# Local attention: values weighed by unnormalised probabilities, sums divided out of the result, which is turned beside the next probabilities

## The chip, the cores and the metric

The kernel runs on one core of a Trainium2 chip. The metric is the device time of one execution in microseconds. The engines are TensorE (PE for its matmuls, PEld for its weight loads), VectorE (DVE), ScalarE (ACT), GpSimd (POOL) and SyncE (SP); they run their own instruction streams and meet only at semaphores.

## What is computed

The reference is a stack of four attention layers and four feed-forward layers on `x` of 8 x 256 x 128. The change touches one part alone, the local attention inside the first feed-forward layer, which runs twice (depth 2) with 8 heads of 64:

```
q = l2norm(q) * qs ; k = l2norm(k) * ksc ; q, k = rotary_xpos(q, k)
sim  = einsum('bhwid,bhwjd->bhwij', bq * 8, bk)
mask = (i < j) | (i > j + WINDOW) | (j == -1)        # WINDOW = 64
attn = softmax(where(mask, -max, sim))
out  = einsum('bhwij,bhwjd->bhwid', attn, bv)
x    = x + out @ wo
```

A query sees its own and the 64 keys before it, so of the 256 x 256 scores of a head only a band is needed.

## The kernel before

`local_phase` (L1637) is called once per depth. It walks over 8 batches x 4 pairs of heads = 32 units `u`, and inside a unit over two query tiles of 128 tokens. The order on every engine is written out by hand: each engine runs its own loop over slots `j`, and each stage of a unit or of a batch has a fixed offset to `j`. I call "slot j" the stretch that begins with the scores of unit j on TensorE.

In slot j TensorE does, in this order:

- L1699, `scores(j)`: eight matmul records into `pS`, which is not doubled, so they wait until VectorE has read the scores of j-1 (`topped`);
- in two slots of four L1731 (`MAKE`: queries and keys of one token tile of a later batch into `pG`), in the other two L1742 (`TURN`: normed queries and keys turned, eight transposes);
- L1754, six transposes of the probabilities of unit j-2 into `pT`; they wait for `normed`, and for both copies of j-3 out of `pT`;
- in two slots of four L1762 (`VALUE`), in the other two L1771 (`OUT`, the projection by `wo`);
- L1709, `weigh(j-3)`: values by turned probabilities. The stationary operand is `m.v` with 64 columns, the moving one `probT` with 128 columns; two heads go to the upper and the lower 64 rows of `pO` in turn, so `pO` holds the result already turned. It waits for `weighed_out`, the copy of the unit before out of `pO`.

VectorE in slot j: L1852 reciprocals of the sums of unit j-1 (after all four exponentials of j-1), L1858 copy of the second head's turned probabilities of j-3, L1868 four fused band-add and row-maximum operations on `pS` of unit j, then per-batch work: L1881, L1885, L1886 (rotation of one token tile, in two slots of four, followed in one of them by L1903 and L1905), L1897 (sums of squares, in the other two), L1912 (copy of turned queries out of `pG`, which TensorE's next TURN waits for), L1919 (projection added to `xn`).

ScalarE in slot j: L1793 copy of the first head's turned probabilities of j-3, L1800 copy of `pO` of j-4 into `oT`, L1805 four exponentials of unit j with their sums, then per-batch copies.

GpSimd in slot j: L1668 squares and L1674 join for a later batch, L1678 and L1680, which multiply the probabilities of unit j-1 by the reciprocals (a 128 x 256 and a 128 x 384 multiplication in place), and L1688 division by the norms.

The loop begins 13 slots ahead of the first scores and ends 8 behind the last. `MAKE` and the rotations end about slot 17; after it come a dozen slots with scores, transposes, weighing, the rest of TURN and VALUE, and OUT.

Of the kernel before, what the change touches and what calls it, by code (L numbers as in the profile page):

```python
# [10 lines left out]
ALU = mybir.AluOpType  # L11
# [106 lines left out]
class Memory:  # L118
# [114 lines left out]
    def hold_local(self, nc, ctx, tag):  # L233

        def sb(name, shape, dt=F32):
            return ctx.enter_context(nc.sbuf_tensor(f"{tag}_{name}", shape, dt))

        def ps(name, shape):
            return ctx.enter_context(nc.psum_tensor(f"{tag}_{name}", shape, F32))

        self.qT = sb("qT", [P, 2, CHUNKS_L0F, S])
        self.kT = sb("kT", [P, 2, CHUNKS_L0F, S])
        self.v = sb("v", [P, 3, QT, L0F_HEADS * WIDE])
        self.prob = sb("prob", [P, 3, 2, 3 * P])
        self.probT = sb("probT", [P, 2, 2, 3 * P])
        self.oT = sb("o_turned", [P, 2, CHUNKS_L0F, S])
        self.raw = sb("raw", [P, QT, 2, L0F_HEADS * WIDE])
        self.squares = sb("squares", [P, QT, 2 * L0F_HEADS * WIDE])
        self.norm = sb("norm", [P, QT, 2 * L0F_HEADS])
        self.inv_norm = sb("inv_norm", [P, QT, 2 * L0F_HEADS])  # L250
        self.top = sb("row_top", [P, 3, 2, QT])
        self.total = sb("row_total", [P, 3, 2, QT])
        self.inverse = sb("inverse", [P, 3, 2, QT])
        self.pS = ps("pS", [P, 2, 512])
        self.pT = ps("pT", [P, 2, 512])
        self.pO = ps("pO", [P, 512])
        self.pG = ps("pG", [P, 3, 512])
# [1342 lines left out]
class Bands:  # L1600
# [3 lines left out]
    def __init__(self, ph):  # L1604
        self.count = B * CHUNKS_L0F
        self.slots = range(-13, self.count + 8)
        self.blanked = ph.sem("blanked")
        self.made_qk, self.taken_raw = ph.sem("made_qk"), ph.sem("taken_raw")
        self.squared, self.rotated = ph.sem("squared"), ph.sem("rotated")
        self.summed, self.rooted = ph.sem("summed"), ph.sem("rooted")  # L1610
        self.bounded, self.inverted = ph.sem("bounded"), ph.sem("inverted")
        self.joined, self.divided = ph.sem("joined"), ph.sem("divided")
        self.turned_qk = ph.sem("turned_qk")
        self.taken_q, self.taken_k = ph.sem("taken_q"), ph.sem("taken_k")
        self.made_v, self.taken_v = ph.sem("made_v"), ph.sem("taken_v")
        self.scored, self.topped, self.exped = ph.sem("scored"), ph.sem("topped"), ph.sem("exped")
        self.reversed, self.normed = ph.sem("reversed"), ph.sem("normed")
        self.turned, self.first_copied, self.second_copied = (ph.sem(n) for n in ("turned", "first_copied", "second_copied"))
        self.weighed, self.weighed_out = ph.sem("weighed"), ph.sem("weighed_out")
        self.projected, self.added = ph.sem("projected"), ph.sem("added")  # L1620
# [16 lines left out]
def local_phase(nc, m, name, w, y, turn_cos, turn_sin, fetch=None):  # L1637
# [5 lines left out]
    with Phase(nc, name) as ph:  # L1643
# [15 lines left out]
        def _(pool):  # L1659
            pool.memset(m.prob[:, :, :, P:P + WIDE].rearrange("p u i n -> p (u i) n"), 0.0).then_inc(a.blanked, 1)  # L1660
            for j in a.slots:
# [8 lines left out]
                if at is not None:  # L1670
# [1 line left out]
                    pool.wait_ge(a.rotated, nth(b, t))  # L1672
                    here = rotating[b % 3][:, t]
                    pool.tensor_tensor(here, here, swapped[:, t], ALU.add).then_inc(a.joined, 1)  # L1674
                u = j - 1
                if a.is_pair(u):
                    pool.wait_ge(a.reversed, u + 1)
                    pool.tensor_tensor(prob(u)[:, :, first], prob(u)[:, :, first],  # L1678
                                       each(m.inverse[:, u % 3, :, 0], P), ALU.mult)
                    pool.tensor_tensor(prob(u)[:, :, second], prob(u)[:, :, second],  # L1680
                                       each(m.inverse[:, u % 3, :, 1], P + WIDE), ALU.mult).then_inc(a.normed, 1)
                at = a.tile_at(j, DIVIDE)
                if at is not None:
                    b, t = at
# [6 lines left out]
        def _(pe):  # L1691
# [10 lines left out]

            def weigh(u):
                b, c = a.where(u)
                for block, (t, chunk) in enumerate(((0, 0), (1, 0), (1, 1))):
                    for i in range(2):
                        rows = slice(i * WIDE, (i + 1) * WIDE)
                        head = (2 * c + i) * WIDE
                        last = pe.matmul(m.pO[rows, t * P:(t + 1) * P], m.v[:, b % 3, chunk, head:head + WIDE],  # L1709
                                         probT(u, i)[:, block * P:(block + 1) * P], start=chunk == 0, stop=chunk == t)  # L1710
                last.then_inc(a.weighed, 1)

            free_qk, free_v = (), None
# [1 line left out]
            for j in a.slots:  # L1715
# [28 lines left out]
                    last.then_inc(a.turned_qk, 1)  # L1744
                    free_qk = ((a.taken_q, nth(b, t)), (a.taken_k, nth(b, t)))
                u = j - 2
                if a.is_pair(u):
                    pe.wait_ge(a.normed, u + 1)
                    if u > 0:
                        pe.wait_ge(a.first_copied, u)  # L1750
                        pe.wait_ge(a.second_copied, u)
                    for i in range(2):
                        for block in range(3):
                            last = pe.transpose(m.pT[:, i, block * P:(block + 1) * P],  # L1754
                                                prob(u)[:, i, block * P:(block + 1) * P], m.k["ident"])
                    last.then_inc(a.turned, 1)
                at = a.tile_at(j, VALUE)
                if at is not None:
# [7 lines left out]
                if at is not None:  # L1766
                    b, t = at
                    pe.wait_ge(*free_v)
                    pe.wait_ge(a.weighed_out, CH * (b + 1))
                    for c in range(CH):  # L1770
                        last = pe.matmul(bankv[:, 0:C], m.oT[:, b % 2, c, t * P:(t + 1) * P],  # L1771
                                         w["wo"][:, c * C:(c + 1) * C], start=c == 0, stop=c == CH - 1)
                    last.then_inc(a.projected, 1)
                    free_v = (a.added, nth(b, t))
# [11 lines left out]
        def _(act):  # L1786
            for j in a.slots:
                u = j - 3
                if a.is_pair(u):
# [1 line left out]
                    if u >= 2:  # L1791
                        act.wait_ge(a.weighed, u - 1)
                    act.activation(probT(u, 0), m.pT[:, 0, 0:3 * P], ACT.Copy).then_inc(a.first_copied, 1)  # L1793
                u = j - 4
                if a.is_pair(u):
                    b, c = a.where(u)
                    act.wait_ge(a.weighed, u + 1)
                    if b >= 2:
                        act.wait_ge(a.projected, QT * (b - 1))
                    act.activation(m.oT[:, b % 2, c, :], m.pO[:, 0:S], ACT.Copy).then_inc(a.weighed_out, 1)  # L1800
                if a.is_pair(j):
                    for t, part in enumerate((first, second)):
                        for i in range(2):
# [43 lines left out]
        def _(dve):  # L1847
            for j in a.slots:
                u = j - 1
                if a.is_pair(u):  # L1850
                    dve.wait_ge(a.exped, 4 * (u + 1))
                    dve.reciprocal(m.inverse[:, u % 3, :, :], m.total[:, u % 3, :, :]).then_inc(a.reversed, 1)  # L1852
                u = j - 3
                if a.is_pair(u):
                    dve.wait_ge(a.turned, u + 1)
                    if u >= 2:
                        dve.wait_ge(a.weighed, u - 1)
                    dve.tensor_copy(probT(u, 1), m.pT[:, 1, 0:3 * P]).then_inc(a.second_copied, 1)  # L1858
                if a.is_pair(j):
                    dve.wait_ge(a.scored, j + 1)  # L1860
                    if j == 0:
# [1238 lines left out]
```

## Time and profile before

| | |
|---|---|
| median of 3 runs | 2636.2 us (2625.6 to 2642.3) |
| profiled execution, own time | 2634.3 us |
| its span | 2632.4 us |
| PE busy / PEld busy | 2032.3 (77%) / 1262.8 (48%) |
| DVE busy / ACT busy / POOL busy | 1511.9 (57%) / 1217.9 (46%) / 1113.7 (42%) |
| first local attention, scores begin at / last projection is added at | 313.1 us / 477.4 us |
| second local attention, the same | 589.8 us / 754.4 us |

Matmuls overlap one another, so a busy PE is not a PE at its peak: how long a group of matmuls holds the engine is read from its start to the start of the next group, not from the sum of its durations. A duration behind DVE or POOL includes time in which the instruction was held inside the engine.

### The profile page before, as it was taken

The numbers are of one execution on the slowest core, as the hardware profiler recorded it, in microseconds if no ns is written. First come the engines' busy times: TensorE is split into PE (matmuls) and PEld (weight loads), VectorE is DVE, ScalarE is ACT, GpSimd is POOL, SyncE is SP. The second block draws the span as 40 slices with busy tenths as digits, with TensorE's granted clock in tenths as the row PEclk, the third lists the DMA queues.
The fourth block names the chain that finished last, engine by engine and source line by source line (L and its number), as shares of the span: only waits on it lengthen the run. The fifth ranks groups of instructions, "written<-read, shape, count | busy, mean of one in ns | idle before, by whom it ended". The sixth has DMA issues, their size and how long they took to land. (4 is left out here: it accounts for less than half of the span.)

```text
span 2632.4 us, 41990 instructions
## 1 busy us (share of the span) xinstructions
PE 2032.3 (77%) x14361; PEld 1262.8 (48%) x14361; DVE 1511.9 (57%) x3598; ACT 1217.9 (46%) x2857; POOL 1113.7 (42%) x1094
## 2 busy tenths in 40 slices
PE   3892579757874888769689859499999999559737
PEld 1442257525652223347467635256666666435425
DVE  5667786468755777534465434455555555567533
ACT  1562377336752467523234313266666666414412
POOL 2320696058811333143210044176767676335222
PEclk7896799878987799879789769699999999869958
DMA  5630000030001433012110012300000000034102
GB/s 143 86 42 0 7 1 1 1 97 1 2 1 20 111 46 47 2 48 55 55 55 1 1 66 67 114 1 1 1 1 1 1 1 1 1 37 51 15 26 61
DMA packets 80029, 83.65 MB, mean 32 GB/s; under 512 B 13985, under 2 KB 75169, under 8 KB 78913
## 3 DMA queue, kind: packets, MB, share of 16 engines
q1 hardware_dynamic: 67568, 59.76, 11.6%
q0 software_dynamic: 10528, 20.44, 2.3%
q8 instruction: 121, 1.98, 0.3%
q10 hardware_dynamic: 1728, 0.79, 0.3%
q14 instruction: 84, 0.68, 0.1%
HBM read 42.33 MB, written 19.05 MB: 23 GB/s over the span
## 5 line engine op out<-in xcount | busy, mean ns | idle before, releaser
L2307 POOL TENSOR_SCALAR L3x_prob<-L3x_prob,L3x_inverse 128x512 f32<-128x512 f32 x256 | 395.6, 1563 | 170.1 <-DVE L3x_inverse L2468 170.1
L2391 ACT ACTIVATE L3x_prob<-L3x_prob,L3x_row_top 128x512 f32<-128x512 f32 x256 | 181.9, 711 | 77.5 <-DVE L3x_row_top L2443 77.5
L2443 DVE CUSTOM_DVE_ANT_0 L3x_prob<-L3x_pS,L3x_mask_now 128x512 f32<-128x512 f32 x256 | 161.6, 687 | 84.4 <-PE L3x_pS L2315 84.4
L922 DVE TENSOR_REDUCE L1x_row_top<-L1x_pS 128x2 f32<-128x1024 f32 x128 | 155.0, 1222 | 57.6 <-PE L1x_pS L737 57.0
L866 ACT ACTIVATE L1x_prob_by_key<-L1x_pX 128x512 f32<-128x512 f32 x256 | 146.0, 597 | 85.6 <-PE L1x_pX L744 82.1
L2328 PEld LDWEIGHTS L3x_pT<-const,L3x_prob 128*128 128x128 f32 x1024 | 114.6, 141 | 51.4 <-issue 48.3
L2328 PE MATMUL L3x_pT<-const,L3x_prob 128*128 128x128 f32 x1024 | 134.9, 275 | 2.2 <-ACT L3x_probT L2398 2.2
L1805 ACT ACTIVATE L0f_prob<-L0f_prob,L0f_row_top 128x128 f32<-128x128 f32 (+1 forms) x256 | 106.5, 417 | 63.7 <-DVE L0f_row_top L1868 63.6
L2315 PE MATMUL L3x_pS<-L3x_kT,L3x_qT 64*128 64x512 f32 x512 | 128.3, 620 | 0.0
L2361 PE MATMUL L3x_pO<-L3x_probT,L3x_v 128*64 128x256 f32 x1024 | 124.6, 385 | 1.7 <-ACT L3x_probT L2398 1.7
L2450 DVE COPY L3x_probT<-L3x_pT 128x512 f32<-128x512 f32 x128 | 88.5, 691 | 60.3 <-PE L3x_pT L2328 60.0
L744 PE MATMUL L1x_pX<-L1x_query_stack,L1x_key_stack 53*128 53x256 bf16 x512 | 97.0, 283 | 13.4 <-DMA L1x_key_stack<-key_mask 9.5
L737 PE MATMUL L1x_pS<-L1x_key_stack,L1x_query_stack 51*128 51x512 bf16 x256 | 98.0, 426 | 10.9 <-DMA L1x_key_stack<-key_mask 8.2
L922 DVE TENSOR_REDUCE L0x_row_top<-L0x_pS 128x2 f32<-128x1024 f32 x64 | 78.0, 1222 | 44.2 <-PE L0x_pS L737 43.5
L2361 PEld LDWEIGHTS L3x_pO<-L3x_probT,L3x_v 128*64 128x64 f32 x1024 | 68.2, 136 | 72.0 <-issue 41.7
L2801 ACT ACTIVATE L3f_prob_by_key<-L3f_pX 128x512 f32<-128x512 f32 x96 | 53.8, 595 | 105.2 <-PE L3f_pX L2675 102.7
L541 PE MATMUL W_pS<-const,xn 128*128 128x128 f32 x112 | 25.4, 421 | 99.0 <-DVE xn L429 99.0
L2398 ACT ACTIVATE L3x_probT<-L3x_pT 128x512 f32<-128x512 f32 x128 | 75.5, 590 | 52.0 <-PE L3x_pT L2328 51.9
L866 ACT ACTIVATE L0x_prob_by_key<-L0x_pX 128x512 f32<-128x512 f32 x128 | 73.2, 596 | 56.9 <-PE L0x_pX L744 56.3
L1731 PE MATMUL L0f_pG<-fw,hT 128*128 128x512 f32 x128 | 78.1, 741 | 26.9 <-ACT L0f_squares L1821 17.4
L1868 DVE CUSTOM_DVE_ANT_0 L0f_prob<-L0f_pS,fw 128x128 f32<-128x128 f32 (+1 forms) x256 | 67.3, 318 | 45.2 <-PE L0f_pS L1699 45.2
L752 PE MATMUL L1x_pO<-L1x_prob_by_key,L1x_value_ones 128*9 128x256 f32 x1024 | 83.7, 403 | 1.1 <-ACT xn L860 1.1
(520 smaller groups left out, 5294.5 us busy)
## 6 DMA issues: line engine op xcount, KB each, us to landing
L0x_key_stack<-xw SPq DMA_DIRECT2D x48, 128.0 KB
L1x_key_stack<-xw SPq DMA_DIRECT2D x96, 64.0 KB
L3f_stacks<-L3f_qk_part SPq DMA_DIRECT2D x96, 64.0 KB
fw<-in_f_L3f SPq DMA_DIRECT2D x1, 4483.5 KB, 13.5
fw<-in_f_L1f POOLq DMA_DIRECT2D x1, 4359.0 KB
fw<-in_f_L0f POOLq DMA_DIRECT2D x1, 3890.0 KB
fw<-in_f_L2f SPq DMA_DIRECT2D x1, 3460.0 KB, 11.1
L0x_query_stack<-xw SPq DMA_DIRECT2D x42, 64.0 KB
```

Of the source, the lines that this page charges most:

```text
L737: return pe.matmul(m.pS[:, j % 2, t * SK:(t + 1) * SK], m.qS[at:at + rows, b % 3, a.chunk(h), t * P:(t + 1) * P], m.kS[at:at + rows, b % 3 ...
L744: return pe.matmul(m.pX[:, c // 2, c % 2 * S:(c % 2 + 1) * S], m.kS[at:at + rows, b % 3, a.chunk(h), c * P:(c + 1) * P], m.qS[at:at + rows ...
L866: act.activation(m.prob[:, n % 8, 2 * half:2 * half + 2, :], m.pX[:, half, :].rearrange("p (c n) -> p c n", n=S), ACT.Exp).then_inc(a.expe ...
L922: dve.tensor_reduce(m.top[:, g % 3, at:at + 2], m.pS[:, j % 2, :].rearrange("p (t k) -> p t k", k=SK), AX_X, ALU.max, negate=True).then_in ...
L1805: act.activation(prob(j)[:, i, part], prob(j)[:, i, part], ACT.Exp, scale=-1.0, bias=m.top[:, j % 3, i, t:t + 1], accum_out=m.total[:, j % ...
L2307: pool.tensor_scalar(prob(u, h, t), prob(u, h, t), m.inverse[:, u % 2, h, t:t + 1], None, ALU.mult).then_inc(a.normed, 1)
L2315: last = pe.matmul(m.pS[:, 2 * t + h, :], m.qT[at:at + WIDE, u % 3, t * P:(t + 1) * P], m.kT[at:at + WIDE, u % 3, :], start=True, stop=True)
L2328: last = pe.transpose(m.pT[:, half, (c * QT + t) * P:(c * QT + t + 1) * P], prob(u, h, t)[:, at:at + P], m.k["ident"])
L2361: last = pe.matmul(m.pO[at:at + WIDE, 0:S], m.v[:, p % 5, t, at:at + WIDE], probT(p, h)[:, t, :], start=t == 0, stop=t == KT - 1)
L2391: act.activation(prob(u, h, t), prob(u, h, t), ACT.Exp, scale=-1.0, bias=m.top[:, u % 2, h, t:t + 1], accum_out=m.total[:, u % 2, h, t:t + ...
L2443: dve.tensor_tensor_reduce(prob(u, h, t), m.pS[:, 2 * t + h, :], m.mask_now[:, b % 2, :], -1.0, 3.0e38, ALU.add, ALU.min, accum_out=m.top[ ...
L2450: dve.tensor_copy(probT(u, h)[:, 2:4, :], turned_half(1)).then_inc(a.high_copied, 1)
```

## The change

Four things are edited, all in the local attention.

1. GpSimd no longer multiplies the probabilities by the reciprocals (L1678 and L1680 go, and the semaphore `normed` with them). Transposes of unit j-2 wait for the exponentials of that unit instead.
2. `weigh` exchanges its operands: the turned probabilities (128 x 128) are stationary now, the values (64 columns) move. The result lies in `pO` untransposed, with queries on partitions. There are as many matmuls as before, and the heads are in the outer loop.
3. VectorE copies `pO` to a new tile `o_pair` and multiplies it by the reciprocals in the same instruction.
4. TensorE turns the two 128 x 128 tiles of `o_pair` of unit j-4 behind the six transposes of unit j-2, into the unused quarter of each `pT` bank; ScalarE copies one of them to `oT`, VectorE the other. ScalarE's 128 x 256 copy of `pO` goes.

```diff
@@ hold_local
-        self.inverse = sb("inverse", [P, 3, 2, QT])
+        self.inverse = sb("inverse", [P, 4, 2, QT])
+        self.o_pair = sb("o_pair", [P, 2, QT, P])
@@ local_phase, gpsimd
-                u = j - 1
-                if a.is_pair(u):
-                    pool.wait_ge(a.reversed, u + 1)
-                    pool.tensor_tensor(prob(u)[:, :, first], prob(u)[:, :, first],
-                                       each(m.inverse[:, u % 3, :, 0], P), ALU.mult)
-                    pool.tensor_tensor(prob(u)[:, :, second], prob(u)[:, :, second],
-                                       each(m.inverse[:, u % 3, :, 1], P + WIDE), ALU.mult).then_inc(a.normed, 1)
@@ tensor, weigh(u)
-                for block, (t, chunk) in enumerate(((0, 0), (1, 0), (1, 1))):
-                    for i in range(2):
-                        rows = slice(i * WIDE, (i + 1) * WIDE)
+                for i in range(2):
+                    for block, (t, chunk) in enumerate(((0, 0), (1, 0), (1, 1))):
                         head = (2 * c + i) * WIDE
-                        last = pe.matmul(m.pO[rows, t * P:(t + 1) * P], m.v[:, b % 3, chunk, head:head + WIDE],
-                                         probT(u, i)[:, block * P:(block + 1) * P], start=chunk == 0, stop=chunk == t)
+                        last = pe.matmul(m.pO[:, t * P + i * WIDE:t * P + (i + 1) * WIDE],
+                                         probT(u, i)[:, block * P:(block + 1) * P], m.v[:, b % 3, chunk, head:head + WIDE],
+                                         start=chunk == 0, stop=chunk == t)
@@ tensor, slot j
                 u = j - 2
-                if a.is_pair(u):
-                    pe.wait_ge(a.normed, u + 1)
+                if a.is_pair(u) or a.is_pair(u - 2):
                     if u > 0:
-                        pe.wait_ge(a.first_copied, u)
-                        pe.wait_ge(a.second_copied, u)
+                        pe.wait_ge(a.first_copied, min(u, a.count))
+                        pe.wait_ge(a.second_copied, min(u, a.count))
+                    if u > 2:
+                        pe.wait_ge(a.o_first_copied, u - 2)
+                        pe.wait_ge(a.o_second_copied, u - 2)
+                    if a.is_pair(u):
+                        pe.wait_ge(a.exped, 4 * (u + 1))
...
+                    if a.is_pair(u - 2):
+                        pe.wait_ge(a.weighed_out, u - 1)
+                        for t in range(QT):
+                            last = pe.transpose(m.pT[:, t, 3 * P:4 * P], m.o_pair[:, u % 2, t, :], m.k["ident"])
                     last.then_inc(a.turned, 1)
@@ scalar, slot j
-                u = j - 4
-                if a.is_pair(u):
-                    b, c = a.where(u)
-                    act.wait_ge(a.weighed, u + 1)
+                if a.is_pair(u - 2):
+                    b, c = a.where(u - 2)
+                    act.wait_ge(a.turned, u + 1)
...
-                    act.activation(m.oT[:, b % 2, c, :], m.pO[:, 0:S], ACT.Copy).then_inc(a.weighed_out, 1)
+                    act.activation(m.oT[:, b % 2, c, 0:P], m.pT[:, 0, 3 * P:4 * P], ACT.Copy).then_inc(a.o_first_copied, 1)
@@ vector, slot j, behind the copy of probT
+                if a.is_pair(u - 2):
...
+                    dve.tensor_copy(m.oT[:, b % 2, c, P:S], m.pT[:, 1, 3 * P:4 * P]).then_inc(a.o_second_copied, 1)
+                u = j - 4
+                if a.is_pair(u):
+                    dve.wait_ge(a.weighed, u + 1)
+                    dve.wait_ge(a.reversed, u + 1)
+                    if u >= 2:
+                        dve.wait_ge(a.turned, u + 1)
+                    dve.tensor_tensor(m.o_pair[:, u % 2, :, :].rearrange("p t (i d) -> p t i d", d=WIDE),
+                                      m.pO[:, 0:S].rearrange("p (t i d) -> p t i d", i=2, d=WIDE),
+                                      each(m.inverse[:, u % 4, :, :].rearrange("p i t -> p t i"), WIDE),
+                                      ALU.mult).then_inc(a.weighed_out, 1)
```

On TensorE a steady slot with MAKE and OUT stands like this in the kernel before (`pS` scores, `pG` made and projected, `pT` turned, `pO` weighed):

```order
L1699 MATMUL L0f_pS<-L0f_kT,L0f_qT 128x128 x2
L1699 MATMUL L0f_pS<-L0f_kT,L0f_qT 128x192 x2
L1731 MATMUL L0f_pG<-fw,hT 128x512 x2
L1754 MATMUL L0f_pT<-const,L0f_prob 128x128 x6
L1771 MATMUL L0f_pG<-fw,L0f_o_turned 128x128 x4
L1709 MATMUL L0f_pO<-L0f_probT,L0f_v 64x128 x6
```

The same slot of TensorE in the changed kernel:

```order
L1694 MATMUL L0f_pS<-L0f_kT,L0f_qT 128x128 x2
L1694 MATMUL L0f_pS<-L0f_kT,L0f_qT 128x192 x2
L1726 MATMUL L0f_pG<-fw,hT 128x512 x2
L1753 MATMUL L0f_pT<-const,L0f_prob 128x128 x6
L1758 MATMUL L0f_pT<-const,L0f_o_pair 128x128 x2
L1775 MATMUL L0f_pG<-fw,L0f_o_turned 128x128 x4
L1703 MATMUL L0f_pO<-L0f_v,L0f_probT 128x64 x6
```

Two transposes have come in behind the six, and the six weighing matmuls write 128 x 64 instead of 64 x 128.

On VectorE the head of a steady slot, up to the first row maximum, is this in the kernel before, with the end of the slot ahead of it:

```order
L1897 TENSOR_REDUCE L0f_norm<-L0f_squares 128x16
L1912 COPY L0f_qT<-L0f_pG 128x4x128
L1852 RECIPROCAL L0f_inverse<-L0f_row_total 128x4
L1858 COPY L0f_probT<-L0f_pT 128x384
L1868 ISA L0f_prob,L0f_row_top<-L0f_pS,fw 128x128
```

And in the changed kernel:

```order
L1916 TENSOR_REDUCE L0f_norm<-L0f_squares 128x16
L1931 COPY L0f_qT<-L0f_pG 128x4x128
L1855 RECIPROCAL L0f_inverse<-L0f_row_total 128x4
L1861 COPY L0f_probT<-L0f_pT 128x384
L1867 COPY L0f_o_turned<-L0f_pT 128x128
L1874 TENSOR_TENSOR L0f_o_pair<-L0f_pO,L0f_inverse 128x256
L1887 ISA L0f_prob,L0f_row_top<-L0f_pS,fw 128x128
```

Two instructions stand between the copy of the turned probabilities and the row maxima of the next unit.

## Rows read from the trace of the kernel before

**Rows 1.** Stretch, length, busy us of PE, PEld, DVE, ACT, POOL; clock, DMA share, GB/s
```profile
313.00:464.00 151.00, 127.91 (x1029) 91.19 (x1030) 116.51 (x385) 112.60 (x369) 119.97 (x92) 0.94 0.00 1
330.00:410.00 80.00, 66.56 (x502) 45.99 (x502) 68.36 (x188) 58.74 (x182) 72.68 (x50) 0.94 0.00 1
428.80:463.60 34.80, 34.21 (x336) 26.34 (x334) 20.14 (x107) 28.16 (x106) 17.46 (x22) 1.00 0.01 1
705.80:740.60 34.80, 34.21 (x337) 26.31 (x334) 20.51 (x108) 29.11 (x111) 17.61 (x22) 1.00 0.01 2
```

**Rows 2.** Waits of PE from 313 to 464: us in total, times, longest
```profile
PE L0f_pG L1742 <- DVE L0f_qT L1912: 12.5, 5, 4.4
PE L0f_pT L1754 <- POOL L0f_prob L1680: 4.0, 3, 2.2
```

**Rows 3.** Timeline of PE in the first tail: start, length, group, idle before
```profile
440.25 0.82 PE L1699 MATMUL L0f_pS<-L0f_kT,L0f_qT 64*128 64x128 f32 x8
441.00 0.87 PE L1754 MATMUL L0f_pT<-const,L0f_prob 128*128 128x128 f32 x6
441.71 1.06 PE L1771 MATMUL L0f_pG<-fw,L0f_o_turned 128*128 128x128 f32 x8
442.70 0.88 PE L1709 MATMUL L0f_pO<-L0f_probT,L0f_v 128*64 128x128 f32 x12
443.51 0.82 PE L1699 MATMUL L0f_pS<-L0f_kT,L0f_qT 64*128 64x128 f32 x8
```

**Rows 4.** Timeline of PE, steady part: scores of units 4, 14, 16, and one wait
```profile
332.65 0.82 PE L1699 MATMUL L0f_pS<-L0f_kT,L0f_qT 64*128 64x128 f32 x8
...
387.86 0.82 PE L1699 MATMUL L0f_pS<-L0f_kT,L0f_qT 64*128 64x128 f32 x8
393.09 1.97 PE L1742 MATMUL L0f_pG<-const,o 128*128 128x128 f32 x8 [4.42 <-DVE L0f_qT L1912]
...
403.43 0.82 PE L1699 MATMUL L0f_pS<-L0f_kT,L0f_qT 64*128 64x128 f32 x8
```

**Rows 5.** Timeline of DVE in the same stretch
```profile
386.16 1.22 DVE L1881 TENSOR_TENSOR h<-L0f_raw,xw 128x1024 f32<-128x1024 f32 x1
387.31 2.38 DVE L1885 TENSOR_TENSOR key_mask<-L0f_raw,xw 128x512 f32<-128x512 f32 x1
389.61 2.82 DVE L1886 TENSOR_TENSOR key_mask<-L0f_raw,xw 128x512 f32<-128x512 f32 x1
392.36 0.68 DVE L1912 COPY L0f_qT<-L0f_pG 128x512 f32<-128x512 f32 x1
```

**Rows 6.** Timeline of POOL in the same stretch
```profile
386.26 2.88 POOL L1688 TENSOR_TENSOR sel<-sel,L0f_inv_norm 128x1024 f32<-128x1024 f32 x1
389.11 2.78 POOL L1674 TENSOR_TENSOR h<-h,key_mask 128x1024 f32<-128x1024 f32 x1
```

**Rows 7.** Timeline of PE, another layer: many weight loads of 128 columns, 16 moving
```profile
1402.87 1.93 PE L2147 MATMUL L2x_pO<-L2x_v,L2x_probT 128*128 128x16 f32 x16
1404.73 0.70 PE L2095 MATMUL L2x_pS<-L2x_kT,L2x_q_block 64*128 64x512 f32 x2
```

**Rows 8.** Instructions of single lines: count, duration ns min/median/max, first and last start
```profile
L1885 DVE TENSOR_TENSOR key_mask<-L0f_raw,xw x10: 677/1098/2383, 317.2 to 411.5; 128x512 f32<-128x512 f32 x10
L1919 DVE TENSOR_TENSOR xn<-xn,L0f_pG x32: 227/287/290, 360.6 to 754.4; 128x128 f32<-128x128 f32 x32
```

**Rows 9.** Groups of the first attention: busy us, mean ns, idle before
```profile
L1885 DVE TENSOR_TENSOR key_mask<-L0f_raw,xw 128x512 f32<-128x512 f32 x10 | 12.9, 1292 | 0.0
L1678 POOL TENSOR_TENSOR L0f_prob<-L0f_prob,L0f_inverse 128x256 f32<-128x256 f32 x32 | 25.4, 795 | 23.6 <-DVE L0f_inverse L1852 23.6
L1680 POOL TENSOR_TENSOR L0f_prob<-L0f_prob,L0f_inverse 128x384 f32<-128x384 f32 x32 | 30.1, 940 | 0.0
L1858 DVE COPY L0f_probT<-L0f_pT 128x384 f32<-128x384 f32 x32 | 17.1, 535 | 1.6 <-PE L0f_pT L1754 1.5
L1800 ACT ACTIVATE L0f_o_turned<-L0f_pO 128x256 f32<-128x256 f32 x32 | 12.2, 381 | 5.2 <-PE L0f_pO L1709 4.9
```

## What I expected before the run

> **What bounds the kernel now.** I read first the busy time by stretch, because the change lives in two stretches of 2632 us. In the first attention, 313 to 464 us [rows 1], no engine is full: PE 127.9 of 151, POOL 120.0, DVE 116.5, ACT 112.6. That average hides two parts. In the tails (428.8 to 463.6, and 705.8 to 740.6) PE is busy 34.21 of 34.80 us, at full clock, and every other engine has slack [rows 1]. The timeline shows it [rows 3]: scores, transposes, projection and weighing follow one another with no idle time, 3.26 us from scores to scores (440.25 to 443.51). In the tail, whatever TensorE gets or loses is time.
>
> In the steady part (330 to 410) POOL is busiest, 72.7 of 80 us, then DVE 68.4 and PE 66.6 [rows 1]. The waits say who is late: PE waits 12.5 us for L1912, VectorE's copy of turned queries, and 4.0 us for POOL's multiplication L1680 [rows 2]. Behind the longest one stands a collision. PE issued scores at 387.86 and could turn queries only at 393.09 [rows 4]; VectorE was in L1885 and L1886 for 2.38 and 2.82 us [rows 5], where L1885 has taken 677 ns at its fastest [rows 8]. They end, to 0.2 us, when POOL's L1688 and L1674 end (389.14, 391.89) [rows 6]. L1688 in turn took 2.88 us, the 1.22 us of L1881 among them. So two-input operations in SBUF on VectorE and GpSimd exclude each other here, and a loser waits out the other's instruction. From unit 4 to unit 16 the scores advance from 332.65 to 403.43 us [rows 4]: 23.6 us for four slots.
>
> One rule bears on this. The Trainium skill, "Perfetto Trace Analysis", Identifying the Most-Contended Engine, says to take the engine of the highest occupancy for the bottleneck and to relieve it first. By that rule the change is aimed well, since POOL leads the steady part; in the tails the trace speaks against it, and its time stands among the rivals, worked out from rows.
>
> **The change, part by part.**
>
> *GpSimd's multiplications go.* 32 x (0.795 + 0.940) = 55.5 us per attention [rows 9], 111 in all, none of it directly on the path. What can come back is PE's wait for L1680, 4.0 us per attention [rows 2], and part of VectorE's losses. A rotation that meets these short instructions loses 0.4 to 0.6 us each time; one that meets L1688 or L1674 loses 1.7 and 2.1 (2.38 and 2.82 less 0.68) [rows 5, 6]. The long ones stay, and without the short ones between them they follow closer on each other, still inside the rotation. From nothing to -8 us per attention; I take -2.
>
> *Weighing exchanges its operands.* Before, 12 records take 0.81 us from their start to the next scores (442.70 to 443.51) [rows 3], 67 ns each: the two heads use different halves of the array and overlap. After, each record loads 128 columns of weights for only 64 moving ones. The nearest row is another layer's L2147, 128 columns loaded and 16 moved: 16 records in 1.86 us (1402.87 to 1404.73), 116 ns each [rows 7]. The projection L1771, 128 loaded and 128 moved, takes 0.99 us for 8, 124 ns [rows 3]. With 16 and 128 moving columns so close, the load sets the pace, and 64 columns lie between. So 12 x 116 = 1.39 us against 0.81: **+0.58 us per slot**. The bounds are +0.68 (by L1771) and, if two heads overlapped as now, 0.
>
> *Two more transposes.* Six take 0.71 us (441.00 to 441.71) [rows 3], so two cost 0.24. **+0.24 us per slot**, 0.82 together. Over 32 units that is 26 us of TensorE work per attention.
>
> *VectorE's copy and multiplication.* The copy of 128 columns out of PSUM lies under L1858's 535 ns for 384 [rows 9]; I take 0.25. The multiplication of 128 x 256 reads PSUM and a broadcast: above L1919's 287 ns for 128 x 128 and below the 535; I take 0.42. L1919, of the same kinds of operand, was never stretched (227 to 290 ns, 32 times [rows 8]), so I let no collision with POOL fall on the new one. About +0.6 us per slot with overlap. In the tail VectorE has room (20.1 of 34.8 us busy [rows 1]; 11 slots x 0.6 = 6.6), so it costs nothing there; without that cover it would be up to 0.6 a slot. In the steady part it delays the row maxima, the rotations, L1912, and so TensorE's next TURN.
>
> *The new waits.* TensorE's two transposes of `o_pair` wait for the multiplication in VectorE's same slot. Queued behind it are VALUE or OUT, weighing and the next scores. The wait for L1858 that was there ends only one copy and one multiplication earlier, and six transposes (0.71 us) now run before it binds. I put nothing on it where VectorE is on time and let it go with the steady part's term where it is late. ScalarE gives up 381 ns per slot [rows 9] for a 128 x 128 copy of some 0.27: nothing, since it is idle 6.6 us of the tail's 34.8 [rows 1].
>
> **The sum.** *Tails.* From the slot at 428.8 there are 14 weighings and about 15 groups of transposes to the end: 14 x 0.58 + 15 x 0.24 = 11.7 us. At the very end a result goes through multiplication, transposes and copy (0.42 + 0.27 + 0.27) where one copy of 0.38 stood, but projections queue there anyway: +0.3. **+12 us per attention.** *Steady part.* 18 weighings and 17 groups of transposes give 14.5 us, against idle time of 151 - 127.9 = 23 us, nearly all of it here [rows 1]. I follow four slots. Two with MAKE keep TensorE busy throughout and grow from 5.0 to 5.8 us each; in the two with TURN the end of the rotation decides, and VectorE reaches it 2 x 0.6 us later, while TensorE, itself later by then, feels only a part of that. The last of the pair then adds 0.8 of its own. That is 24.8 us where 23.6 stood on average, +1.2 for four slots; over some 4.5 such groups +5.5, and the 2 us of relief beside later stalls is in this. **+5.5 us per attention.** Two attentions: 2 x 17.5 = +35. Against the profiled execution's own 2634.3 us this gives 2669.3; the median of the three runs lies 1.9 higher, so 2671. I say **2670 us**, +1.3%.
>
> For VectorE's two new instructions the Trainium skill, "VectorE: DVE Perf Modes", The TRN2 errata, has 120 + N cycles at 0.96 GHz for a PSUM source. By that estimate they take 392 and 258 ns; the trace's neighbours agree, and the sum goes by the rows.
>
> **The rivals.**
>
> - *Relief pays (same).* The lighter GpSimd keeps clear of the rotations, VectorE is on time and PE's waits in the steady part disappear: 22 us of idle go, 14.5 of work come, -8. The tails' +12 remains. 2 x 4 = +8: 2642. For it: what the rotations lose, in L1885 alone 12.9 - 10 x 0.68 = 6 us per attention [rows 8, 9], and L1886 is like it. Against it: the largest losses are to L1688 and L1674, which stay.
> - *Both engines late (slower still).* The steady part hides none of its 14.5 us, since VectorE grows as TensorE does: 2 x (12 + 14.5) = +53, 2687. For it: PE has already several slots there without idle time, and DVE is at 85% [rows 1]. Against: PE has 23 us of idle to put work into.
> - *Most-contended engine (faster).* TensorE takes narrow moving operands as cheaply as it takes two overlapping heads now, so weighing costs nothing more and only the transposes come (+0.24 x 32 = 7.7 per attention, half hidden: +4), and the steady part falls by its collisions and the wait for L1680, -8 to -10. 2 x (-5) = -10: 2626; and if also the moving halves shorten weighing by 0.2 us, 2 x (-5 - 6) = -22: 2614. It decides if a weighing record takes under some 75 ns. L2147's 116 ns [rows 7] speaks plainly against it. The occupancy rule of "Perfetto Trace Analysis" (the Trainium skill) would expect this side.
> - *Nothing happens.* Excluded: GpSimd's 64 pairs of instructions are gone and TensorE's tail has no room.
>
> **How the numbers follow.** The forecast (2655 to 2685): 0.55. Relief pays: 0.20. Both late: 0.20. Faster: 0.05. Within 1% of 2636 (about what a measurement of this kernel can tell from no change) ends at 2662.6: the relief case and a fifth of the forecast's fall inside it, 0.31; slower holds the rest, 0.65; faster 0.04. The range that leaves out no more than 2 in 10 reaches into both neighbours: 2643 to 2693.
>
> **What would show it.** Right: in the tail, from scores to scores some 4.1 us where 3.26 stood, PE still without idle time; a weighing record each 110 to 125 ns; VectorE's multiplication at 0.4 us and unstretched; PE still waiting over 8 us per attention for the copy of turned queries; rotations still stretched to 1.1 to 2.8 us by L1688's and L1674's successors. Wrong: weighing records spaced by 60 to 70 ns (faster case); a steady part under 23 us for four slots (relief); transposes of `o_pair` waiting for the multiplication by over 5 us per attention (both late, by the new wait). The prediction as a whole fails if the rest of the kernel, outside the two attentions, moves.

## The result, and the profile after

| | before | changed |
|---|---|---|
| median | 2634.5 us (2625.6 to 2642.3, 4 runs) | 2698.6 us (2697.7 to 2703.4, 4 runs) |
| ratio | | 1.0246, 95% interval 1.0218 to 1.0273: slower |
| profiled execution, span | 2632.4 us | 2701.4 us |
| POOL busy in the whole kernel | 1113.7 us | 1013.0 us |
| first attention, scores of unit 0 to those of unit 21 | 115.7 us | 135.0 us |
| the same in the second | 116.1 us | 134.9 us |
| unit 21 to unit 31, first / second | 34.7 / 34.7 us | 41.3 / 41.3 us |
| unit 31 to the last projection, first / second | 13.8 / 13.8 us | 17.5 / 17.5 us |

The three stretches grow by 19.1, 6.6 and 3.7 us per attention, 59 us in two, of the 64 between the medians. The last two are the tail that had been sized at +12 (10.3 measured). The first is the steady part, sized at +5.5; it also holds the first slots and three of the tail's.

Busy time by stretch, after; the columns are those of [rows 1]. First attention, its steady part, both tails, and 6.7 us of one slot that is shown further down:

```profile
311.60:462.60 151.00, 127.34 (x860) 101.23 (x860) 120.72 (x359) 93.10 (x302) 72.57 (x32) 0.89 0.00 1
348.00:428.00 80.00, 70.35 (x460) 56.06 (x460) 64.74 (x185) 48.26 (x153) 41.00 (x20) 0.87 0.00 1
446.60:488.00 41.40, 41.20 (x355) 36.30 (x354) 26.31 (x129) 27.23 (x109) 1.81 (x1) 1.00 0.01 2
753.80:795.20 41.40, 41.20 (x355) 36.28 (x354) 26.36 (x129) 27.13 (x109) 1.82 (x1) 1.00 0.01 2
404.20:410.88 6.68, 6.68 (x31) 5.58 (x31) 4.47 (x17) 3.38 (x12) 1.79 (x1) 0.59 0.00 0
```

POOL fell from 72.7 to 41.0 of 80 us in the steady part, and yet that part became slower; TensorE's granted clock fell there from 0.94 to 0.87, so PE's 70.35 us are partly the same work at the lower level. Waits from 311.6 to 490 (us in total, times, longest), against [rows 2]:

```profile
POOL L0f_squares L1670 <- ACT L0f_raw L1822: 53.9, 10, 8.9
...
PE L0f_pG L1737 <- DVE L0f_qT L1931: 21.3, 5, 6.0
DVE L0f_o_pair L1874 <- PE L0f_pO L1703: 17.0, 19, 2.4
```

The wait for POOL's multiplication is gone. The wait for VectorE's copy of turned queries grew from 12.5 to 21.3 us, five times again.

PE in the tail, which answers to [rows 3]:

```profile
456.20 0.82 PE L1694 MATMUL L0f_pS<-L0f_kT,L0f_qT 64*128 64x128 f32 x8
456.95 0.87 PE L1753 MATMUL L0f_pT<-const,L0f_prob 128*128 128x128 f32 x6
457.67 0.38 PE L1758 MATMUL L0f_pT<-const,L0f_o_pair 128*128 128x128 f32 x2
457.88 1.06 PE L1775 MATMUL L0f_pG<-fw,L0f_o_turned 128*128 128x128 f32 x8
458.78 1.45 PE L1703 MATMUL L0f_pO<-L0f_v,L0f_probT 128*128 128x64 f32 x12
460.16 0.82 PE L1694 MATMUL L0f_pS<-L0f_kT,L0f_qT 64*128 64x128 f32 x8
```

From scores to scores it is 3.96 us where 3.26 stood: weighing holds the engine 1.38 us (458.78 to 460.16; 115 ns a record) instead of 0.81, the two transposes take 0.21, the projection 0.90 instead of 0.99.

The long slot of the steady part. PE, against [rows 4]:

```profile
399.76 0.82 PE L1694 MATMUL L0f_pS<-L0f_kT,L0f_qT 64*128 64x128 f32 x8
404.20 1.97 PE L1737 MATMUL L0f_pG<-const,o 128*128 128x128 f32 x8 [3.62 <-DVE L0f_qT L1931]
405.96 1.49 PE L1753 MATMUL L0f_pT<-const,L0f_prob 128*128 128x128 f32 x6
407.24 0.63 PE L1758 MATMUL L0f_pT<-const,L0f_o_pair 128*128 128x128 f32 x2
407.67 1.92 PE L1765 MATMUL L0f_pG<-fw,hT 128*128 128x512 f32 x2
409.38 1.57 PE L1703 MATMUL L0f_pO<-L0f_v,L0f_probT 128*128 128x64 f32 x12
410.88 0.82 PE L1694 MATMUL L0f_pS<-L0f_kT,L0f_qT 64*128 64x128 f32 x8
```

DVE and POOL in the stretch ahead of it, against [rows 5, 6]:

```profile
391.11 1.22 DVE L1900 TENSOR_TENSOR h<-L0f_raw,xw 128x1024 f32<-128x1024 f32 x1
392.25 0.68 DVE L1904 TENSOR_TENSOR key_mask<-L0f_raw,xw 128x512 f32<-128x512 f32 x1
392.85 0.68 DVE L1905 TENSOR_TENSOR key_mask<-L0f_raw,xw 128x512 f32<-128x512 f32 x1
...
396.82 1.66 DVE L1900 TENSOR_TENSOR h<-L0f_raw,xw 128x1024 f32<-128x1024 f32 x1
398.41 2.83 DVE L1904 TENSOR_TENSOR key_mask<-L0f_raw,xw 128x512 f32<-128x512 f32 x1
401.17 2.38 DVE L1905 TENSOR_TENSOR key_mask<-L0f_raw,xw 128x512 f32<-128x512 f32 x1
403.47 0.68 DVE L1931 COPY L0f_qT<-L0f_pG 128x512 f32<-128x512 f32 x1
```

```profile
393.65 1.89 POOL L1670 TENSOR_TENSOR L0f_squares<-L0f_raw 128x1024 f32<-128x1024 f32 x1 [4.22 <-ACT L0f_raw L1822]
395.50 1.90 POOL L1683 TENSOR_TENSOR sel<-sel,L0f_inv_norm 128x1024 f32<-128x1024 f32 x1
397.36 3.33 POOL L1676 TENSOR_TENSOR h<-h,key_mask 128x1024 f32<-128x1024 f32 x1
400.66 2.34 POOL L1683 TENSOR_TENSOR sel<-sel,L0f_inv_norm 128x1024 f32<-128x1024 f32 x1
```

And two of VectorE's lines in the whole kernel, the new multiplication and one of the rotation (count, duration ns min/median/max, first and last start):

```profile
L1874 DVE TENSOR_TENSOR L0f_o_pair<-L0f_pO,L0f_inverse x64: 406/423/425, 335.5 to 807.5; 128x256 f32<-128x256 f32 x64
L1904 DVE TENSOR_TENSOR key_mask<-L0f_raw,xw x32: 677/1531/2840, 269.4 to 733.0; 128x512 f32<-128x512 f32 x32
```

The rotation of the batch's first token tile runs undisturbed, 2.4 us. The second takes 6.7 us, because POOL goes from the squares straight into division, join and division, and each of VectorE's three instructions meets one of them. L1904 ends 0.55 us after POOL's join does (401.24 against 400.69), and L1905 0.55 us after the second division (403.55 against 403.00): each ends a little less than its own 0.68 us behind the instruction that held it. TensorE then turns, transposes and makes values at a granted clock of 0.59, mostly the lower level (1.97 us for TURN where 1.09 is the undisturbed length), so the slot takes 11.1 us (399.76 to 410.88). That happens in every group of four slots: those from unit 12 on last 5.7, 4.8, 11.1, 5.7, 5.7, 4.8 and 11.1 us, and the other attention shows the same to 0.03 us.

### The profile page after: what moved, and what is told of

Same layout as the page of the kernel before. It is cut to its first block and busy times, and to the rows that moved or that the text cites. A ratio compares the mean times of both kernels' runs of the same rounds, so it can differ in the third digit from the quotient of the medians.

```text
span 2701.4 us, 42423 instructions
## 1 busy us (share of the span) xinstructions
PE 2100.6 (78%) x14488; PEld 1343.1 (50%) x14489; DVE 1558.6 (58%) x3726; ACT 1211.7 (45%) x2857; POOL 1013.0 (37%) x966
## 5 line engine op out<-in xcount | busy, mean ns | idle before, releaser
L2347 PE MATMUL L3x_pT<-const,L3x_prob 128*128 128x128 f32 x1024 | 134.8, 275 | 2.2 <-ACT L3x_probT L2417 2.2
L738 PE MATMUL L1x_pS<-L1x_key_stack,L1x_query_stack 51*128 51x512 bf16 x256 | 97.8, 426 | 10.9 <-DMA L1x_key_stack<-key_mask 8.3
L1703 PEld LDWEIGHTS L0f_pO<-L0f_v,L0f_probT 128*128 128x128 f32 x768 | 94.9, 195 | 16.1 <-issue 16.1
L542 PE MATMUL W_pS<-const,xn 128*128 128x128 f32 x112 | 25.7, 424 | 99.1 <-DVE xn L430 99.1
L1703 PE MATMUL L0f_pO<-L0f_v,L0f_probT 128*128 128x64 f32 x768 | 93.9, 273 | 0.0
## 6 DMA issues: line engine op xcount, KB each, us to landing
L0x_key_stack<-xw SPq DMA_DIRECT2D x48, 128.0 KB
```

The source lines that it names most:

```text
L738: return pe.matmul(m.pS[:, j % 2, t * SK:(t + 1) * SK], m.qS[at:at + rows, b % 3, a.chunk(h), t * P:(t + 1) * P], m.kS[at:at + rows, b % 3 ...
L1703: last = pe.matmul(m.pO[:, t * P + i * WIDE:t * P + (i + 1) * WIDE], probT(u, i)[:, block * P:(block + 1) * P], m.v[:, b % 3, chunk, head: ...
L2347: last = pe.transpose(m.pT[:, half, (c * QT + t) * P:(c * QT + t + 1) * P], prob(u, h, t)[:, at:at + P], m.k["ident"])
```

## The experiments

All times are medians; ratios are to the kernel before, which measured 2634.5 to 2636.9 us next to them; "start to unit 21" is the stretch of the table above, first / second attention. Theory A says that the order in which GpSimd's long instructions meet VectorE's rotations sets the steady part; theory B, that it is the new work of TensorE and VectorE. "Four steady slots" are the mean of the twelve from unit 4 to unit 16.

### The short multiplications come back, on data that nobody reads

```diff
@@ changed kernel, gpsimd (tiles, semaphore and memsets left out)
...
+                u = j - 1
+                if a.is_pair(u):
+                    pool.wait_ge(a.reversed, u + 1)
+                    if u > 0:
+                        pool.wait_ge(a.filled_in, u)
+                    pool.tensor_tensor(m.spare[:, 1, :, first], m.spare[:, 0, :, first], each(m.unit[:, :, 0], P), ALU.mult)
+                    pool.tensor_tensor(m.spare[:, 1, :, second], m.spare[:, 0, :, second], each(m.unit[:, :, 1], P + WIDE), ALU.mult).then_inc(a.filled_in, 1)
```

> The changed kernel, in which GpSimd again does two multiplications per unit of the old sizes at the old place, on a spare tile that nobody reads. Theory A (order): in the changed kernel GpSimd's long join and division follow squares at once and so fall on the second rotation of every batch, 4 us each time; with the short ones back in between the rotation meets 0.4 to 0.6 us losses more often, and the time falls from 2699 to 2675-2690 although GpSimd does 110 us more. Theory B (work): the growth of the steady part is TensorE's and VectorE's own new work; the time stays at 2699 or rises by up to 10 us.

2689.9 us, ratio 1.0198 (1.0157 to 1.0239); start to unit 21 124.7 / 128.3 us where the changed kernel has 135. GpSimd got its 111 us of multiplications back and the attentions became 17 us shorter by the trace (9 by the medians; the two intervals just overlap). That is for theory A, against B, at the upper end of what A allowed (2675 to 2690). The slots lost their regularity: five of the ten long ones are 6.2 to 7.6 us, the others 9.7 to 11.1. What is left above the kernel before, 10.6 us per attention (126.5 against 115.9), is about TensorE's new work, as the floor further down gives it.

### One wait more: GpSimd stays out of the rotations

```diff
@@ changed kernel, gpsimd, ahead of the division
                 if at is not None:
                     b, t = at
+                    if t == 0 and b + 1 < B:
+                        pool.wait_ge(a.rotated, nth(b + 1, 1))
                     pool.wait_ge(a.inverted, b + 1)
```

> The changed kernel with one wait more: GpSimd starts the division of a batch (and the join and division behind it) only when VectorE has finished both rotations of the next batch. Theory A: the long slot of each four (11 to 12 us) shrinks to 5 to 6.5 us, since nothing stands in the second rotation; four slots take about 22 us instead of 27.3, over some 5 groups in each of two attentions: 2699 falls to 2645-2660. Theory B: no change, 2695-2705.

2641.5 us, ratio 1.0016 (0.9998 to 1.0035); start to unit 21 107.6 / 107.6 us. One wait took 57 us off the changed kernel, 3.5 us more than theory A's range allowed. Four steady slots take 20.4 us, 3.2 less than in the kernel before, and the long slot is 4.8 us. Steady part and tail, columns as above:

```profile
340.00:418.00 78.00, 77.52 (x591) 63.26 (x590) 66.93 (x236) 61.10 (x197) 47.21 (x24) 1.00 0.01 2
418.70:460.00 41.30, 41.10 (x353) 36.27 (x352) 26.22 (x129) 27.12 (x109) 1.78 (x1) 1.00 0.01 2
```

TensorE is busy 77.5 of 78 us at full clock. VectorE's L1906, the changed kernel's L1904, is back to its undisturbed length (min/median/max):

```profile
L1906 DVE TENSOR_TENSOR key_mask<-L0f_raw,xw x10: 680/684/2377, 314.7 to 403.7; 128x512 f32<-128x512 f32 x10
```

The 20.4 us also say what VectorE's new 0.6 us per unit cost once collisions are gone: nothing, since between 340 and 418 us TensorE hardly ever waits.

### The exchange of operands alone

```diff
@@ kernel before, weigh(u)
-                        last = pe.matmul(m.pO[rows, t * P:(t + 1) * P], m.v[:, b % 3, chunk, head:head + WIDE],
-                                         probT(u, i)[:, block * P:(block + 1) * P], start=chunk == 0, stop=chunk == t)
+                        last = pe.matmul(m.pO[:, t * P + i * WIDE:t * P + (i + 1) * WIDE],
+                                         probT(u, i)[:, block * P:(block + 1) * P], m.v[:, b % 3, chunk, head:head + WIDE],
+                                         start=chunk == 0, stop=chunk == t)
```

> The kernel before with only the operands of weighing exchanged (probabilities stationary, values moving); the result is not turned, so what is projected is not the reference's. Both theories: the tails grow by 14 x 0.58 = 8 us per attention; the steady part by between 0 and 18 x 0.58 = 10 us: 2634 + 16 to 37, I expect 2655. Weighing records 116 ns apart. If heads still overlapped: 2634.

2675.6 us, ratio 1.0145 (1.0101 to 1.0188): +39 us. The kernel leaves out the turning back of the result. Weighing in the tail:

```profile
450.94 1.45 PE L1708 MATMUL L0f_pO<-L0f_v,L0f_probT 128*128 128x64 f32 x12
452.32 0.82 PE L1699 MATMUL L0f_pS<-L0f_kT,L0f_qT 64*128 64x128 f32 x8
```

1.38 us where 0.81 stood, +0.57 against +0.58 worked out; with the projection's -0.09 the ten slots from unit 21 to 31 grow by 4.3 us. The steady part grows by 8.3 / 11.1 us, on average nearly what 18 weighings bring (10.4). How much of that is the weighing itself is not shown: collisions moved too, and the last two long slots of each attention take 10.9 to 11.4 us here, 5.3 to 10.8 in the kernel before. The two attentions together grow by 31 us where the expectation of 2655 had 21; another 8 us lie in other layers, of which more at the end.

### GpSimd's multiplications taken away alone

```diff
@@ kernel before, gpsimd: both multiplications removed; tensor:
-                    pe.wait_ge(a.normed, u + 1)
+                    pe.wait_ge(a.exped, 4 * (u + 1))
```

> The kernel before without GpSimd's two multiplications per unit; the probabilities stay unnormalised, so the result is not the reference's. Nothing is added on TensorE or VectorE. Theory A: the second rotation of each batch now always meets the long instructions; the steady part grows by some 5 to 10 us per attention: 2640-2655. Rival (relief, as I had booked it with -2 us per attention, at most -8): 2618-2632.

2650.1 us, ratio 1.0043 (1.0021 to 1.0066). A kernel that only lost 111 us of GpSimd's work became 13 us slower. Start to unit 21: 123.3 / 123.5 us against 115.7 / 116.1. POOL and PE around its long slot, one timeline of each:

```profile
387.85 1.90 POOL L1668 TENSOR_TENSOR L0f_squares<-L0f_raw 128x1024 f32<-128x1024 f32 x1 [4.33 <-ACT L0f_raw L1812]
389.70 2.88 POOL L1681 TENSOR_TENSOR sel<-sel,L0f_inv_norm 128x1024 f32<-128x1024 f32 x1
392.55 2.78 POOL L1674 TENSOR_TENSOR h<-h,key_mask 128x1024 f32<-128x1024 f32 x1
```

```profile
391.75 0.82 PE L1692 MATMUL L0f_pS<-L0f_kT,L0f_qT 64*128 64x128 f32 x8
396.53 1.60 PE L1735 MATMUL L0f_pG<-const,o 128*128 128x128 f32 x8 [3.96 <-DVE L0f_qT L1905]
```

The pattern is that of the changed kernel, without any of its new work: long slots of 9.8 to 11.7 us in every group of four. The relief that had been booked at -2 us per attention is +7.5.

### The floor: no multiplications, and the wait

```diff
@@ the kernel of the section above, gpsimd, ahead of the division
+                    if t == 0 and b + 1 < B:
+                        pool.wait_ge(a.rotated, nth(b + 1, 1))
```

> The kernel before without GpSimd's multiplications (result unnormalised, not the reference's) and with the wait of e2. It is the floor that TensorE's work of before allows. Collision theory: four steady slots about 18 us, no slot over 5.5 us; 2 x (5.2 x 4.5) = 47 us under the kernel before: 2588-2600, against 2650 without the wait. If the growth in e4 had another cause: 2640-2655.

2591.3 us, as the collision theory had it, ratio 0.9839 (0.9809 to 0.9868); start to unit 21 99.1 / 97.4 us, four steady slots 18.7 us. Against it the collisions cost 25 us per attention in the kernel without multiplications (123.4), 17.6 at most in the kernel before (115.9, of which GpSimd's multiplications as such may hold a part); and in the changed kernel 27.4 (135.0 against 107.6 with the wait). The new work costs 107.6 - 98.3 = 9.3 us in the steady part once collisions are gone; that is TensorE's, since VectorE's share is hidden. And GpSimd's relief does pay beside the wait: 2591.3 us here, against 2629.8 with the wait alone in the next section.

### The wait in the kernel before

```diff
@@ kernel before, gpsimd, ahead of the division
+                    if t == 0 and b + 1 < B:
+                        pool.wait_ge(a.rotated, nth(b + 1, 1))
```

> The kernel before with the one wait of e2: GpSimd's division and join begin when both rotations of the next batch are done. GpSimd was busy 91% of the steady part, so there is little room to shift its work. If collisions set the steady part here too: four slots fall from 23.3 to between 19 and 21 us, 12 to 18 us per attention: 2600-2612. If GpSimd's own load sets it, the shifted work comes late, the probabilities wait behind it in GpSimd's queue and the time stays at 2630-2650 or rises.

2629.8 us, ratio 0.9974 (0.9956 to 0.9992), start to unit 21 112.4 / 115.3 us. It is a little faster, by far not by 12 us per attention, so the first guess missed; the second had the cause, with a range that began 0.2 us above the result. TensorE's wait for the copy of turned queries fell from 12.5 to 6.9 us. But GpSimd's queue is full there, and what it puts off returns as a wait of TensorE's transposes for L1680, 6.4 us where 4.0 stood ([rows 2]); on the weight loads it is 10.1 where 6.5 stood:

```profile
PEld L0f_pT L1756 <- POOL L0f_prob L1680: 10.1, 8, 3.4
PE L0f_pG L1744 <- DVE L0f_qT L1914: 6.9, 3, 3.2
PE L0f_pT L1756 <- POOL L0f_prob L1680: 6.4, 4, 2.6
```

So the removed multiplications do give room; the changed kernel only doesn't use it.

### VectorE's multiplication twice

```diff
@@ changed kernel, vector, ahead of the multiplication (tile and semaphore left out)
...
+                    if u > 0:
+                        dve.wait_ge(a.again, u)
+                    dve.tensor_tensor(m.o_again[:, u % 2, :, :].rearrange("p t (i d) -> p t i d", d=WIDE),
+                                      m.pO[:, 0:S].rearrange("p (t i d) -> p t i d", i=2, d=WIDE),
+                                      each(m.inverse[:, u % 4, :, :].rearrange("p i t -> p t i"), WIDE),
+                                      ALU.mult).then_inc(a.again, 1)
```

> The changed kernel with VectorE's multiplication of the result done twice (the first copy into a spare tile): +0.35 to 0.42 us of VectorE per unit, 12 us per attention. If VectorE's added work is what lengthens the steady part: +0.4 us in each pair of slots with a rotation and in the tails nothing, +5 us or more per attention: 2708-2718. If the collision alone sets the long slot: the long slot grows by 0.4 to 0.8 us, 5 times in each attention: 2701-2707. If VectorE is hidden wholly: 2699.

2705.3 us, ratio 1.0262 (1.023 to 1.0293), which the interval does not tell from the changed kernel's 1.0246. The median fell into the band of the second guess, but not by its reason: start to unit 21 is 134.8 / 134.9 us, within 0.3 us of the changed kernel, and the long slots do not grow (11.1 to 12.0 us, as in the changed kernel). VectorE's added work is hidden, and the collision's length does not move with it: the third guess had the mechanism.

### The copy that TensorE waits for goes ahead of the rotation

```diff
@@ changed kernel, vector, ahead of the rotation (and taken out behind it)
+                at = a.tile_at(j, TURN)
+                if at is not None:
+                    b, t = at
+                    dve.wait_ge(a.turned_qk, nth(b, t))
...
```

> The changed kernel with VectorE's copy of turned queries moved ahead of the rotation in its slot. TensorE's recorded wait is for this copy. If the copy's place is the cause: TensorE's wait of 3.6 to 6 us in the long slot goes, 2650-2665. If the stretched rotation is the cause: the wait moves behind the next transposes, which need VectorE's copies of the next slot, and the slot shortens only by TensorE's turning that now runs ahead, 1 to 2 us of 11: 2680-2690.

2701.3 us, ratio 1.0263 (1.0232 to 1.0294): no gain, and both guesses' ranges missed. Its profiled execution took 2679.2 us and four others 2698 to 2708, a spread of 28 us, the widest of any kernel here; its cause stays open. So the trace below is of an execution unlike the others. In it the stretch is 128.0 / 128.3 us, the long slots still last 8.1 to 11.3, and the wait has moved to the transposes, as the second guess said:

```profile
PE L0f_pT L1753 <- DVE L0f_o_turned L1867: 14.4, 5, 4.2
```

In that execution, moving the copy that TensorE was recorded to wait for did not remove the long slot. That the stretched rotation is the cause rests on the wait for both rotations, not on this run.

### Two attempts at a faster kernel

```diff
@@ kernel before with the wait for both rotations, class Bands
-    START = 2
+    START = 8
```

> An attempt to beat both: the kernel before with the wait of e2 (as e5) and with the squares of all eight batches made by ScalarE out of PSUM, as the kernel already does for the first two, instead of by GpSimd. GpSimd loses 3.8 us per batch, ScalarE gains 2.4 (it was busy 58.7 of 80 us). Collision theory: four steady slots fall from 22.2 (e5) to 19.5-21 us, 2605-2618. If ScalarE becomes the one that is late: the wait of TensorE for the raw copies grows and it ends at 2625-2645.

> As e9, with ScalarE making the squares of five batches of eight. Collision theory: between e5 and e9, 2610-2622. If ScalarE is late in e9, this one is the faster of the two.

Making the squares of all eight batches on ScalarE gives 2602.0 us, ratio 0.9884 (0.9859 to 0.991); of five batches (START = 5) 2618.1 us, ratio 0.9929 (0.9905 to 0.9953). The first is 1.2% faster than the kernel before and 3.6% faster than the changed one, and 3 us better than its forecast; since five batches give less, ScalarE is not late yet. START = 8 without the wait was not run, so the two edits' shares stay open. Start to unit 21 is 102.0 / 104.3 us, 3 to 7 from the floor, and the tail is the old one (34.7 us), because weighing kept its cheap form. From 340 to 410 us:

```profile
340.00:410.00 70.00, 63.45 (x519) 45.78 (x518) 55.53 (x193) 63.55 (x194) 54.23 (x46) 0.98 0.01 2
```

ScalarE is busy 91% of it now, and POOL 77%.

## Why the prediction was wrong in size, step by step

- **Direction and the tail: right.** TensorE sets the tail and took its new work in full, 3.96 us a slot where 4.1 was said. "+0.58 us per slot" for weighing measured 0.57 and, alone, 0.58; the load of 128 columns sets the pace (115 ns a record, 116 read from another layer). "+0.24" for two transposes measured 0.21. The tail came to +10.3 of +12.
- **"Two with MAKE keep TensorE busy ... while TensorE, itself later by then, feels only a part": failed.** The steady part was "+5.5 us per attention"; it is +19.1. With the relief of 2 us in it, that let 7.5 of TensorE's 14.5 us of new work through; 9.3 came through once collisions were gone (107.6 against 98.3), so this term was short by 1.8. The idle time lies mostly where a late rotation makes it, 12.5 of the 23 us in five waits, and the work comes in every slot. The sum is off as well: two slots of MAKE at +0.8 and the last of the pair at +0.8 make +2.4 for four slots at the least, not the +1.2 of "24.8 us where 23.6 stood".
- **The relief, "from nothing to -8 us per attention; I take -2": failed, with the wrong sign.** This is the larger error. Measured alone it is +7.5 per attention, 9.5 from what was booked. The last 2.3 us of the 19.1 (19.1 - 9.3 - 7.5) is what collisions cost more beside the new work (27.4 against 25.1 without it). I had written the cause down, that the long instructions would follow closer on each other inside the rotation, and then priced it as a gain. The bound should have held a loss: three VectorE instructions that each meet a long one lose 4.3 us (1.66, 2.83 and 2.38 against 1.22, 0.68 and 0.68), once in each group of four.
- **VectorE's multiplication and copy: sized right, put in the wrong place.** They took 423 ns and 280 ns against 0.42 and 0.25, and the multiplication was never stretched (406 to 425 ns in 64). The estimates of 392 and 258 ns lay 7 and 8% below. But the prediction let both delay the rotation and so the path; with the multiplication doubled, nothing changes.
- **The reading of the collision: right in kind, loose in size.** "They end, to 0.2 us, when POOL's" instructions end is not what [rows 5, 6] show: L1885 and L1886 end at 389.69 and 392.43, 0.55 us after 389.14 and 391.89. The waiting instruction finishes most of its own 0.68 us after the other ends. So VectorE and GpSimd meet not at semaphores alone, but also in such instructions.
- **The rivals.** "Both engines late" (2687) was nearest, for a reason that was not its own: 9.3 of TensorE's 14.5 us came through, and VectorE was late by collisions, not by its new work. That its 2687 lies nearest is luck. "Relief pays" ended on the other side. What was lacking was a rival in which removing GpSimd's work costs time.
- **Of the signs I named,** 4.1 us in the tail, the record's 110 to 125 ns, the unstretched multiplication and rotations still stretched all came true; "still waiting over 8 us" came as 21.3, and four steady slots at 27.1 us lay outside every case.
- **Open:** about 5 us between the medians lie outside the attentions (10.2 in the profiled execution, which was the slowest of its four runs), in layers that the change doesn't touch. They lie behind the second attention: from its last projection to the end it is 1878.0 us before and 1888.7 in the changed kernel. None of the twelve kernels here edits those layers, and in their profiled executions the same stretch took 1873 to 1893 us, so the 10 us are within what it varies anyway, and the sign "the rest of the kernel moves" is not met clear of that. Why it varies is open.

The Trainium skill, "GPSIMD Engine Reference", Specifications, lists the SBUF interfaces as shared with VectorE, with contention for VectorE instructions that have two SBUF inputs or use both ports. The trace agrees: the rotations, with two SBUF inputs, were held up to 2.2 us (L1904 took 2.84 us at most), while the new multiplication, with one input in PSUM, never was.

The Trainium skill, "Perfetto Trace Analysis", Identifying the Most-Contended Engine, says to optimize the engine with the highest occupancy first. Followed alone this misled here: POOL led the steady part with 91%, and taking 111 us off it made the kernel 13 us slower. With the wait that keeps it out of the rotations, the same relief took 38 us off (2629.8 to 2591.3).

## What to carry to other kernels

Where instructions of two engines hold each other up, as VectorE's rotations and GpSimd's joins and divisions did here, the work that is removed had also set the order in which the rest met. Ask which long instruction moves up into the gap, and put a loss into the bounds. A cheap remedy is a wait that keeps the loaded engine's long instructions out of the other's critical group, if it has room: in the changed kernel it was worth 57 us, in the kernel before, where GpSimd was full, 6. And before exchanging a matmul's operands, count loaded columns: here 64 of them, on two halves of the array, cost 67 ns a record; 128 cost 112 to 124, with 16, 64 or 128 columns moving.

## What the runs showed of the hardware that I had not expected

- Removing short instructions slowed this pipeline by making it regular. With them in, collisions varied (the third slot of a group took 5.3 to 10.8 us); without them all five groups of an attention hit the worst one.
- An idle TensorE paid twice. After 3.6 us without work at 399.76 us the next TURN took 1.97 us instead of 1.09, the transposes 1.49 instead of 0.82, the values 1.92 instead of 1.02; the granted clock from 404.20 to 410.88 us is 0.59. Of the 11.1 us slot, 4.8 are work at full clock (the slot's length in the kernel with the wait for both rotations), 3.6 to 3.8 are the wait and the rest, about 2.6, goes to the lower clock; that is an estimate by subtraction. In the kernel with the wait for both rotations the granted clock of the steady part is 1.00, in the changed one 0.87.
